# A transformer layer on eight cores: the feed-forward half tile packed, six down products reordered, and the weight maximum taken elsewhere

### Which function is being tuned?

```python
def layer(x):                                  # x: 4 x 512 x 1024, float32
    x = x + layernorm(attention(layernorm(x)))     # 32 heads of 32, ALiBi, causal
    x = x + layernorm(ffn(layernorm(x)))
    return x

def ffn(y):                                    # INTER = 2752, int32 weights in -127..127
    g = (y @ w_gate.T) * s_gate
    u = (y @ w_up.T) * s_up
    return ((silu(g) * u) @ w_down.T) * s_down
```

### Which lines change?

The gate and up weights of the half tile lie side by side in the stationary operand, so that one pass gives gate in partitions 0 to 63 and up in 64 to 127. The low part of its `h` is put into partitions 64 to 127 below the high part, against a doubled copy of its down weights. The second token tile's down products of the last six hidden tiles (`HELD`) are done after all of the first token tile's; the rings of down weights and of `h` grow from 3 to 8 for that, in memory that is free by then. The maximum over partitions of the weight maximum is read after the first token tile's statistics, and SyncE loads it into a register ahead of its waits for the stores.

```diff
-RAW, GU_RING, WD_RING, H_RING = 6, 4, 3, 3
+RAW, GU_RING, WD_RING, H_RING = 6, 4, 8, 8
 LAG = 2
+HELD = 6
...
+                if j < IF:
+                    sp.dma_start(gu_raw[n][:], w_gu[j]).then_inc(gu_loaded[n], 16)
+                    sp.dma_start(wd_raw[n][:], w_down[j * P:j * P + rows, :]).then_inc(wd_loaded[n], 16)
+                else:
+                    sp.dma_start(gu_raw[n][:, 0, :, :], w_gu_last).then_inc(gu_loaded[n], 16)
+                    sp.dma_start(wd_raw[n][0:2 * IL, :], w_down_last).then_inc(wd_loaded[n], 16)
...
+            sp.wait_ge(w_peak_ready, 1)
+            peak = sp.value_load(w_peak[0:1, 0:1].bitcast(I32), min_val=0)
             for t in range(SLOTS):
                 sp.wait_ge(out_stored[t], 16 * OH)
-            sp.wait_ge(w_peak_ready, 1)
-            with sp.If(sp.value_load(w_peak[0:1, 0:1].bitcast(I32), min_val=0) > EXACT_BITS):
+            with sp.If(peak > EXACT_BITS):
...
             def gate_up(run, j, low):
...
+                if j == IF:
+                    pe.wait_ge(gu_hi_ready, 2 * tile + 2)
+                    wait(pe, h_ready, tile - GU_RING + 1)
+                    passes = [(gu_hi[n], yt_hi), (gu_hi[n], yt_lo)]
...
+                    for k, (ws, ys) in enumerate(passes):
+                        for c in range(KC):
+                            mm = nc.tensor.matmul(gu_bank[n][0:2 * IL, 0:QW], ws[:, 0, c, 0:2 * IL], ys[:, c, :],
+                                                  start=(k == 0 and c == 0), stop=(k == len(passes) - 1 and c == KC - 1))
...
-            def down(run, tiles, low):
-                for t in range(SLOTS):
+            def down(run, tiles, slots, low):
+                for t in slots:
                     for n in range(OH):
                         for j in tiles:
...
-                            passes = [(hi, wh), (lo, wh)] + ([(hi, wd_lo[raw_slot(j)])] if low else [])
-                            for k, (hs, ws) in enumerate(passes):
+                            passes = [(hi, wh, P), (lo, wh, P)] if j < IF else [(hi, wh, 2 * IL)]
...
+                            for k, (hs, ws, count) in enumerate(passes):
...
             def hidden_layer(run, low):
                 for j in range(IT):
                     gate_up(run, j, low)
-                    if j >= LAG:
-                        down(run, [j - LAG], low)
-                down(run, range(IT - LAG, IT), low)
+                    k = j - LAG
+                    if k >= 0:
+                        down(run, [k], range(SLOTS) if k < IT - HELD else range(1), low)
+                down(run, range(IT - LAG, IT), range(1), low)
+                down(run, range(IT - HELD, IT), range(1, SLOTS), low)
...
+                    up = gu_bank[k % GU_RING][:, QW:2 * QW] if k < IF else gu_bank[k % GU_RING][IL:2 * IL, 0:QW]
...
+                    low = h_lo[tile % H_RING][:] if k < IF else h_hi[tile % H_RING][IL:2 * IL, :]
+                    nc.vector.tensor_tensor(low, h_f[tile % 2][0:rows, :],
                                             h_hi[tile % H_RING][0:rows, :].bitcast(F32), ALU.subtract).then_inc(h_lo_ready, 1)
...
                     norm = statistics(halves_of(res[t]), [(ffn_out, SLOTS * OH * run + OH * t + h + 1) for h in range(OH)])
+                    if run == 0 and t == 0:
+                        dve.wait_ge(w_row_ready, 16)
+                        nc.vector.tensor_reduce(w_peak[:], w_max_row[:], AX.X, ALU.max).then_inc(w_peak_ready, 1)
...
             finish(0)
-            dve.wait_ge(w_row_ready, 16)
-            nc.vector.tensor_reduce(w_peak[:], w_max_row[:], AX.X, ALU.max).then_inc(w_peak_ready, 1)
```

More of the change, by code:

```diff
@@ L72, in rows_of, with down_rows @@
     return P if j < IF else IL
+def down_rows(j):
+    return P if j < IF else 2 * IL
 def build(nc, x, mask_in, k_rows, q_rows, w_qk, w_v, b_qk, b_v, w_out, b_out,
-          w_gu, w_gu_last, w_down, s_gu, s_gu_last, s_down, ident_in, out):
+          w_gu, w_gu_last, w_down, w_down_last, s_gu, s_gu_last, s_down, ident_in, out):
     q_rows_dram = nc.dram_tensor("q_rows_dram", [GROUPS, 2, HPG * QW], F32, kind="Internal").ap()
@@ L144, in build @@
         o_sum = [sb(f"o_sum{n}", [P, QW], F32) for n in range(2)]
+        o_at = cursor[0]
         o_hi = sb("o_hi", [P, KC, QW], F32R)
@@ L168, in build @@
         h_hi = [sb(f"h_hi{n}", [P, QW], F32R, at=stack_at + 16 * KB + KB * n) for n in range(H_RING)]
-        h_lo = [sb(f"h_lo{n}", [P, QW], F32R, at=stack_at + 19 * KB + KB * n) for n in range(H_RING)]
+        h_lo = [sb(f"h_lo{n}", [P, QW], F32R, at=o_at + 8 * KB + KB * n) for n in range(H_RING)]
         yt_hi = sb("yt_hi", [P, KC, QW], F32R, at=probs_at)
@@ L177, in build @@
         gu_hi = [sb(f"gu_hi{n}", [P, 2, KC, P], F32R, at=v_at + 8 * KB * n) for n in range(GU_RING)]
-        wd_at = [v_at + 8 * KB * GU_RING, v_at + 8 * KB * GU_RING + 4 * KB, wv_at + 24 * KB]
+        wd_at = [v_at + 8 * KB * GU_RING, v_at + 8 * KB * GU_RING + 4 * KB, wv_at + 24 * KB, wv_at + 28 * KB,
+                 xt_at + 24 * KB, xt_at + 28 * KB, o_at, o_at + 4 * KB]
         wd_hi = [sb(f"wd_hi{n}", [P, DIM], F32R, at=a) for n, a in enumerate(wd_at)]
@@ L347, in load_hidden @@
                     wait(sp, down_done, last + 1)
-                src = w_gu[j] if j < IF else w_gu_last
-                sp.dma_start(gu_raw[n][:, :, :, 0:rows], src).then_inc(gu_loaded[n], 16)
-                sp.dma_start(wd_raw[n][0:rows, :], w_down[j * P:j * P + rows, :]).then_inc(wd_loaded[n], 16)
+                if j < IF:
[4 more added lines that the diff above has]
+                    sp.dma_start(wd_raw[n][0:2 * IL, :], w_down_last).then_inc(wd_loaded[n], 16)
             def store_out(run, t):
@@ L589, in gate_up @@
             def gate_up(run, j, low):
-                tile, rows = run * IT + j, rows_of(j)
+                tile = run * IT + j
                 n = j % GU_RING
+                if j == IF:
+                    pe.wait_ge(gu_hi_ready, 2 * tile + 2)
+                    wait(pe, h_ready, tile - GU_RING + 1)
+                    passes = [(gu_hi[n], yt_hi), (gu_hi[n], yt_lo)]
+                    if low:
+                        pe.wait_ge(gu_seen, 2 * tile + 2)
+                        passes.append((gu_lo[raw_slot(j)], yt_hi))
+                    for k, (ws, ys) in enumerate(passes):
+                        for c in range(KC):
+                            mm = nc.tensor.matmul(gu_bank[n][0:2 * IL, 0:QW], ws[:, 0, c, 0:2 * IL], ys[:, c, :],
+                                                  start=(k == 0 and c == 0), stop=(k == len(passes) - 1 and c == KC - 1))
+                        if k == 0:
+                            mm.then_inc(gu_done, 1)
+                    mm.then_inc(gu_done, 1)
+                    return
                 for w in range(2):
@@ L597, in gate_up @@
                         wait(pe, h_ready, tile - GU_RING + 1)
-                    dst = gu_bank[n][0:rows, w * QW:(w + 1) * QW]
+                    dst = gu_bank[n][:, w * QW:(w + 1) * QW]
                     passes = [(gu_hi[n], yt_hi), (gu_hi[n], yt_lo)]
@@ L607, in gate_up @@
                         for c in range(KC):
-                            mm = nc.tensor.matmul(dst, ws[:, w, c, 0:rows], ys[:, c, :], start=(k == 0 and c == 0),
+                            mm = nc.tensor.matmul(dst, ws[:, w, c, :], ys[:, c, :], start=(k == 0 and c == 0),
                                                   stop=(k == len(passes) - 1 and c == KC - 1))
                     mm.then_inc(gu_done, 1)
-            def down(run, tiles, low):
-                for t in range(SLOTS):
+            def down(run, tiles, slots, low):
+                for t in slots:
                     for n in range(OH):
                         for j in tiles:
-                            tile, count = run * IT + j, rows_of(j)
+                            tile = run * IT + j
                             if t == 0 and n == 0:
@@ L627, in down @@
                             hi, lo, wh = h_hi[tile % H_RING], h_lo[tile % H_RING], wd_hi[tile % WD_RING]
-                            passes = [(hi, wh), (lo, wh)] + ([(hi, wd_lo[raw_slot(j)])] if low else [])
-                            for k, (hs, ws) in enumerate(passes):
+                            passes = [(hi, wh, P), (lo, wh, P)] if j < IF else [(hi, wh, 2 * IL)]
+                            if low:
+                                passes.append((hi, wd_lo[raw_slot(j)], rows_of(j)))
+                            for k, (hs, ws, count) in enumerate(passes):
                                 mm = nc.tensor.matmul(o_bank[t][n][:], hs[0:count, t * P:(t + 1) * P],
@@ L735, in gu_high @@
             def gu_high(run, j, w):
-                tile, rows, n = run * IT + j, rows_of(j), raw_slot(j)
+                tile, n = run * IT + j, raw_slot(j)
                 act.wait_ge(gu_loaded[n], 16 * loads_of(run, j))
                 wait(act, gu_done, 2 * (tile - GU_RING) + w + 1)
```

(21 more changed lines are left out.)

### Where does the old version spend its time?

The page is one execution under the profiler, slowest core; times in us unless marked ns, Lnnn a source line. Parts: engine busy times, 40 slices in busy tenths (PEclk is TensorE's granted clock), DMA queues, the critical chain, the costliest instruction groups (busy, mean ns, idle before and its releaser), DMA issues.

```text
span 395.5 us, 6128 instructions; the slowest of 8 cores (383.9 to 395.5 us)
## 1 busy us (share of the span) xinstructions
PE 351.5 (89%) x2148; PEld 307.3 (78%) x2148; DVE 257.7 (65%) x473; ACT 208.0 (53%) x359; POOL 128.0 (32%) x111
## 2 busy tenths in 40 slices
PE   1699979499999999897699979799999999999980
PEld 1488869388898889786577858599999999999950
DVE  4694026448557567868368767999977777777353
ACT  1532025436464566666377846468676567654311
POOL 0738647165455353558274700400000000000002
PEclk9999999889999999999699999989999999999995
DMA  6930775846426364776759050999999788610003
GB/s 171 353 121 2 191 190 206 228 133 186 123 63 193 102 165 147 204 206 194 240 158 304 29 161 0 283 319 338 342 340 348 287 302 291 232 32 2 1 0 110
DMA packets 27131, 72.15 MB, mean 182 GB/s; under 512 B 5477, under 2 KB 10741, under 8 KB 24406
## 3 DMA queue, kind: packets, MB, share of 16 engines
q1 hardware_dynamic: 27098, 71.73, 58.3%
HBM read 64.38 MB, written 7.42 MB: 182 GB/s over the span
## 4 chain that ended last, share of the span: by engine, by line
PE 64%; DVE 10%; DMA 8%; issue 8%; ACT 4%; POOL 3%; SPq 1%; DVEq 0%; ACTq 0%; POOLq 0%
PE bank L608 22%; PE bank L630 10%; PE bank L433 10%; PE bank L409 9%; PE bank L555 5%; DMA w_raw<-in_w_qk 3%; PE bank L534 3%; DVE probs L955 3%; PE bank L479 2%; DMA wv_raw<-in_w_v 2%; ACT pt_hi L722 2%; PE bank L526 2%; DVE bn L840 2%; DMA qk_dram<-qk_parts 1%; DMA k_stack<-qk_dram 1%
## 5 line engine op out<-in xcount | busy, mean ns | idle before, releaser
L977 DVE TENSOR_TENSOR pt_lo<-bank,pt_hi 128x256 fp32r<-128x256 f32 x64 | 35.6, 558 | 39.5 <-ACT pt_hi L722 38.3
L1101 POOL TENSOR_TENSOR rstd<-var_eps,neg_half 128x1 f32<-128x1 f32 x10 | 5.5, 549 | 158.5 <-DVE var_eps L843 158.5
L715 ACT ACTIVATE probs<-probs,neg_max 128x256 f32<-128x256 f32 x64 | 38.1, 613 | 28.3 <-DVE neg_max L955 26.4
L921 DVE TENSOR_REDUCE w_max<-gu_raw 128x1 f32<-128x1024 int32 (+1 forms) x44 | 51.9, 1184 | 0.0
L608 PE MATMUL bank<-yt_hi,gu_hi 128*128 128x256 f32 (+1 forms) x352 | 50.1, 286 | 0.7 <-ACT yt_hi L751 0.7
L608 PE MATMUL bank<-yt_lo,gu_hi 128*128 128x256 f32 (+1 forms) x352 | 50.1, 286 | 0.0
L608 PEld LDWEIGHTS bank<-yt_hi,gu_hi 128*128 128x128 f32 (+1 forms) x352 | 47.1, 192 | 2.5 <-ACT yt_hi L751 0.9
L955 DVE CUSTOM_DVE_ANT_0 probs<-bank,mask 128x256 f32<-128x256 f32 x64 | 33.1, 551 | 23.3 <-PE bank L526 22.1
L608 PEld LDWEIGHTS bank<-yt_lo,gu_hi 128*128 128x128 f32 (+1 forms) x352 | 46.0, 193 | 0.0
L739 ACT ACTIVATE gu_hi<-gu_raw 128x1024 fp32r<-128x1024 int32 (+1 forms) x44 | 44.9, 1029 | 0.0
L1130 POOL TENSOR_TENSOR w_lo<-w_raw,w_hi 128x1024 fp32r<-128x1024 f32 x16 | 39.3, 2457 | 1.3
(11 more groups left out here) (96 smaller groups left out, 720.7 us busy)
## 6 DMA issues: line engine op xcount, KB each, us to landing
gu_raw<-in_w_gu SPq DMA_DIRECT2D x21, 1024.0 KB, 9.9
wd_raw<-in_w_down SPq DMA_DIRECT2D x21, 512.0 KB, 11.0
w_raw<-in_w_qk SPq DMA_DIRECT2D x16, 512.0 KB, 6.5
k_stack<-qk_dram SPq DMA_DIRECT2D x24, 256.0 KB, 5.6
wv_raw<-in_w_v SPq DMA_DIRECT2D x8, 512.0 KB, 8.7
qk_dram<-qk_parts SPq DMA_DIRECT2D x16, 256.0 KB, 2.6
wo_raw<-in_w_out SPq DMA_DIRECT2D x8, 512.0 KB, 7.7
q_stack<-qk_dram SPq DMA_DIRECT2D x24, 128.0 KB
```

The costliest lines, as they stand in the source:

```text
L715: nc.scalar.activation(pr, pr, ACT.Exp, bias=neg_max[:, m % 2, i:i + 1], scale=-1.0).then_inc(exp_done, 1)
L921: nc.vector.tensor_reduce(top, src, AX.XY if w < 2 else AX.X, ALU.max, apply_absolute_value=True).then_inc(seen, 1)
L977: nc.vector.tensor_tensor(pt_lo[n % 2][at], tr_bank[i][:, 0:WIDTH[i]].rearrange("p (j q) -> p j q", q=P), pt_hi[n % 2][at].bitcast(F32), A ...
```

### What were the times without the change?

| what | value |
|---|---|
| time, median of 3 runs | 395.59 us (391.99 to 397.83) |
| profiled execution: span of the slowest core (core 6) | 395.5 us |
| spans of the other cores | 383.9 to 393.9 us |
| busy share of TensorE, VectorE, ScalarE, GpSimd | 89%, 65%, 53%, 32% |
| chain that ended last, by engine | TensorE 64%, VectorE 10%, DMA 8%, issue 8% |
| granted TensorE clock, 270 to 380 us | 1.00 |
| granted TensorE clock, 380 us to the end | 0.70 |
| TensorE, VectorE, ScalarE busy in 350 to 360 us | 10.00, 8.15, 6.06 us |
| DMA share in 330 to 350 us, and in 350 to 360 us | 0.65, 0.00 |
| store of one output half (256 KB), issue to landing | 2.3 us |

### Did it help?

The kernel now needs 1.5% less time.

| | before | after |
|---|---|---|
| time, median | 396.13 us (391.99 to 397.83, 4 runs) | 388.36 us (388.22 to 389.45, 4 runs) |
| ratio after / before | | 0.9847, 95% interval 0.9808 to 0.9885 |
| profiled execution, slowest core | 395.5 us | 386.7 us |

The account below looks back on a forecast made before the run. From 256 us TensorE alone was taken to bound the kernel, at the end its work and what follows its last matmul. 3.6 + 0.5 + 0.9 = 5.0 us off 395.59 gave 390.6 us, range 387.0 to 394.0.

Parts of the forecast that it names:

- its three terms: Whole kernel: 3.6 us from TensorE's earlier end, 0.5 from the work after it, 0.9 behind the last add.
- TensorE ends 3.6 us earlier: TensorE's end: savings of 1.8, 0.9 and 1.4 us, less a 0.5 us wait for the half tile's low part.
- 1.8 + 0.9 + 1.4 = 4.1: TensorE: 1.8 us from 16 fewer gate/up matmuls, 0.9 from four fewer down matmuls, 1.4 from seven height changes gone.
- wait of 0.5 us for the half tile's low part: TensorE after the half tile's gate/up: low part takes 1.92 us, six matmuls between cover 1.4, leaving 0.5.
- Moves work without removing any: Second token tile's down products on TensorE: holding back six was said to move work and remove none.
- After TensorE, 0.5 us: Second tile's finishing chain: GpSimd's wait for the first tile's add and a little VectorE queueing go, saving 0.5 us.
- The tail, 0.9 us: Last add to span's end, 5.6 us: register load ahead of the stores' end saves 0.9, between 0 and 3.3.
- the rest holds SyncE's load of the peak into a register: Behind the last add: of 5.6 us the store takes 2.3; the remainder was said to contain this load.
- The rival: Thinner stretches between gate/up blocks starve TensorE on VectorE, clock halved for last 15 us: 405 us; slower by over 2%: 0.03.

### Why was the prediction right, and where a step of it failed?

Most of the measured 6.0 us (ratio 0.9847, interval 0.9808 to 0.9885) is accounted for by single edits, each read from the first down product to the end of the span, median of the cores. The chain of kernels that adds one part at a time goes 125.8 us before; 123.0 with the half tile packed; 122.4 with six products held back as well; 120.9 with the weight maximum taken between the token tiles; 120.2 with SyncE's register load ahead of the waits for the stores. The main cause is TensorE's shorter work on the half tile (2.8 of 5.6 us), the second the early maximum (1.5), then the load (0.7) and the holding (0.6). The sizes depend on the order in which the parts are added: the holding gives 1.2 where the maximum is already early, and the early maximum gives 0.9 in the kernel before.

**The direction and the size.** Forecast were 390.6 us, 387.0 to 394.0, and within 2%; measured were 388.36 us and 1.5%. The forecast gain of 5.0 us lies inside the measured interval of the ratio (4.5 to 7.6 us). That the sum came out near is in part luck: against this stage its three terms were 0.4 and 0.5 us too large and 1.6 us too small.

**TensorE ends 3.6 us earlier.** It ended 3.2 us earlier. With packing alone the half tile's gate/up saved 1.7 us (107.80 to 106.07) and its down products, together with the vanished changes of height, 2.3 (6.88 to 4.57 us): 4.0 where 1.8 + 0.9 + 1.4 = 4.1 was forecast. The price of a change of height was read from the gaps as 0.2 us; with three of seven changes taken away TensorE ended 0.57 us earlier, so that is shown. The forecast wait of 0.5 us for the half tile's low part was the term off in size: the held order cost 0.9 us against the unheld one, 111.5 us against 110.6. The low part came 1.92 us after the last gate/up matmul's end, exactly as forecast. But the six matmuls between them had started 0.18 us before that end (369.71 us), and 0.14 us passed from the low part to the next matmul (371.95), which so starts 0.86 us later than the pace of 0.23 us a matmul would have had it.

**"Moves work without removing any".** True of TensorE, and the wrong account to keep. Were TensorE's end all that counts, holding would lose 0.9 us. Without it VectorE works on the first token tile's statistics when TensorE finishes: with packing alone TensorE ended 4.0 us earlier and the last add only 2.8, because VectorE took up the second tile's last products 0.9 us late and ran without a gap. Held back, they find VectorE idle for 1.8 us. With two tiles' products held instead of six the changed kernel's last add came 0.4 us later, although TensorE ended 0.9 us earlier, and the stage took 121.35 us against 120.2; the other 0.8 us are slower stores behind the last add. The prediction priced this queue as it stood before (0.5) and not as it would stand once TensorE was 4 us faster.

**After TensorE, 0.5 us.** Nothing came of it: 5.60 us from TensorE's end to the last add before, 5.63 after. GpSimd's wait behind the first tile's add did go, as forecast: the second root starts 2.43 us after TensorE's end, where it started after 2.98. But the freed order set new pairs side by side. VectorE's add (380.38 to 381.07) now starts ahead of GpSimd's root, which took 0.94 us instead of 0.55, and VectorE's scaling (from 381.52) ahead of GpSimd's shift, which took 0.53 instead of 0.32. These 0.6 us ate the gain, since the last add waits for a scaling that waits for the shift. With that add moved away the root took 0.55 us again on all cores, which shows the add to be the cause; for the shift no run shows it as directly. The Trainium skill, "SBUF — State Buffer", section "SBUF: two separate sides", says that VectorE and GpSimd share one pair of ports under an exclusive lock: of a GpSimd instruction and a VectorE instruction that has two SBUF inputs (against a GpSimd instruction that reads SBUF) or runs in a two-port mode, the one that starts first keeps the pair for its whole length and the other waits. The trace agrees for the root: it ended 0.41 us after the add, which reads two tiles, and it was not slow where GpSimd had started first. The shift ended 0.04 us after the scaling, which fits too; that the scaling ran in a two-port mode isn't seen.

**The tail, 0.9 us.** It gave 2.5 us (5.55 to 3.04). The failed step is "the rest holds SyncE's load of the peak into a register": the load is 0.7 us of it, near the estimate, but the larger part, 1.5, belongs to the place of the maximum, which the prediction took only for a transfer to be hidden. Every engine waits for this value, loads it and jumps past the code of the second run; with the maximum behind the last add that whole sequence stood at the kernel's end. With the maximum put back in the changed kernel (load also behind the stores) 5.23 us stayed behind the last add, with it early 3.76. Seen from the last store's landing, the kernel before ended 3.1 us behind it; with the maximum early and the load still late, both kernels end 1.15 us behind it on every core; with the load early too, 0.48. So the load is worth 0.67 us once the maximum is early (with the maximum late it was never moved); the early maximum is worth some 2.0, of which later landings of the stores take back 0.5 us in the changed kernel and 1.2 in the one before. In the kernel before (core 6) three instruction packets were fetched 2.0 to 2.3 us after the maximum's end, and the kernel ended 3 us later; in the kernel after two packets came 6 and 9 us before the end, ahead of the last add, and three smaller ones behind it. The Trainium skill, "Runtime: NRT & Kernel Launch", section "Instruction fetch mechanics", says that a taken branch out of the fetched window has to wait for its target by DMA; the trace agrees in that packets follow the maximum. Which engine ends last, and how the 5.3 us from the maximum to the end of the kernel before divide among load, jump and fetch, isn't shown, since the profile doesn't show branches.

**The rival.** Forecast as 405 us was a TensorE starved by VectorE where only four down matmuls stand between gate/up blocks, with the clock halved. Nothing of it came: TensorE never waited there (gate/up 3.82, down 0.93 us for four), and the granted clock was 1.00, the level of 2.4 GHz, in 350 to 378 us. Its premise, a VectorE busy 4.5 us of each 4.75 us tile, fails too, on core 0: VectorE was busy 3.71 us of the first such 4.80 us (358.2 to 363.0 us) and 2.59 of the next (363.0 to 367.8), since by then it has hardly any weights of later tiles to take the maximum of.

What stays open: 0.4 us between the stage's 5.6 and the ratio's 6.0, well inside the interval, and why stores land up to 4.5 us after their issue where the maximum is early and the stores lie close together. Their closeness alone isn't it: in the kernel before they lie as close and land in 2.0 to 2.8 us.

### What carries over to other kernels?

When a bottleneck engine's last stretch is shortened, reprice what hangs behind it at the new speed: the next engine's queue may take the gain, and an order that gives it one output early can be worth its price on the first engine. A value that all engines branch on should be ready before the last work, and loaded before the last wait: taken last, it left 5.3 us from its end to the end of the kernel before. Half-height pieces of fp32r products are worth stacking to full height: here it saved 1.7 us of gate/up passes and 2.3 of down passes and changes of height.

### What did the runs show of the hardware?

- A change between 64 and 128 rows from one matmul to the next costs 0.2 us on 512-column fp32r products (a gap of 0.36 us on the weight load, where equal heights show none), in both directions; a change of output bank doesn't. With three of seven such changes taken away TensorE ended 0.57 us earlier.
- A GpSimd operation of 0.55 us on 128 values took 0.94 us beside a 0.69 us VectorE add that had started 0.16 us before it; started first, or with the add moved away, it takes 0.55.
- With an early maximum the span ended 0.48 us behind the landing of the last 256 KB store on every core where SyncE had already loaded its register, and 1.15 us behind it where the load came after the waits for the stores.
- With the weight maximum early, the slowest 256 KB store of the kernel before took 3.1 to 4.5 us to land instead of 2.1 to 2.8, which gave back part of the gain.
- The first 96 gate/up matmuls of the stage took 11.7 us on some cores and 13.0 to 13.1 on others, in kernels with the same code there (the longer time on 6 of 8 cores in the profiled execution before, on none after, and on 6 of 8 with the packing alone), with a granted clock of 0.86 in 258 to 266 us of core 6 before, a mix of the levels of 1.2 and 2.4 GHz, and 1.00, the higher one, in the same stretch of core 0 after. In the 8 us ahead of it TensorE had been busy for 5.66 us in both, at a granted clock of 0.93 and of 1.00. It is not the change's doing and adds 1.4 us of scatter.
